# Attention with post-norm layer: the value matmuls of a key tile in one issue of 512 columns instead of two of 256

## The diff under test

The values of a key tile are issued in one piece of 512 columns in the odd step 2kt + 3, for every key tile; the even steps issue no values. The wait for the exp, the count of `pv_done` per key tile and the order of the accumulation stay. After the last step, only key tile 3 of the last group is left to issue.

```diff
--- before.py
+++ after.py
@@ -836,28 +836,25 @@
                                     start=True, stop=True)
                 ins.then_inc(st_ready, 1)
 
-            def values(g, q, kt, part):
+            def values(g, q, kt):
 
 
                 opens, closes = q % 2 == 0 and kt == 0, q % 2 == 1 and kt == 3
-                n0, n1 = (0, T) if opens or closes else (T // 2 * part, T // 2 * part + T // 2)
-                if part == 0:
-                    pe.wait_ge(exp_done, 8 * g + 2 * kt + 2)
-                elif n1 - n0 == T:
+                pe.wait_ge(exp_done, 8 * g + 2 * kt + 2)
+                for j in range(J):
+                    ins = pe.matmul(o_ps[32 * j:32 * j + 32, :], v_slot[:, q, j, kt], probs[:, kt, j, :],
+                                    start=opens, stop=closes)
+                ins.then_inc(pv_done, 1)
+
+            def values_behind(g, q, s, first_of_all):
+
+                if s % 2 == 0:
                     return
-                for j in range(J):
-                    ins = pe.matmul(o_ps[32 * j:32 * j + 32, n0:n1], v_slot[:, q, j, kt], probs[:, kt, j, n0:n1],
-                                    start=opens, stop=closes)
-                if n1 == T:
-                    ins.then_inc(pv_done, 1)
-
-            def values_behind(g, q, s, first_of_all):
-
-                kt, part = (s // 2 - 1, 0) if s % 2 else (s // 2 - 2, 1)
+                kt = s // 2 - 1
                 if kt >= 0:
-                    values(g, q, kt, part)
+                    values(g, q, kt)
                 elif not first_of_all:
-                    values(g - 1, (q - 1) % G, kt + 4, part)
+                    values(g - 1, (q - 1) % G, kt + 4)
 
             def transpose_y(oct_i):
 
@@ -969,8 +966,7 @@
                 batch(b, False, False)
             batch(B - 1, False, True)
             pe.wait_ge(res_done, 2 * B - 2)
-            values(N - 1, G - 1, 2, 1)
-            values(N - 1, G - 1, 3, 0)
+            values(N - 1, G - 1, 3)
             transpose_y(2 * B - 1)
 
             tile = [st_ps[:, t // 2, t % 2, 0:128] for t in range(TILES)]
```

## The computation

```python
q = (x @ wq.T + bq).reshape(b, h, t, d)      # h = 16, d = 8; k and v likewise
q, k = rope(q), rope(k)                      # one rotation, that of row t
scores = einsum('bhqd,bhkd->bhqk', q, k) / sqrt(d)
p = softmax(scores, axis=-1)
o = einsum('bhqk,bhkd->bhqd', p, v)
o = o.transpose(0, 2, 1, 3).reshape(b, t, m)
x = layernorm(x + o @ wo.T + bo)
# of the 16 experts only number 1 has a gate that matters
y = relu(x @ W1[1] + b1[1]) @ W2[1] + b2[1]
out = layernorm(x + y)
```

## The kernel as it stood

| | |
|---|---|
| median of 3 runs | 304.62 us (302.77 to 304.78) |
| span of the profiled execution | 302.6 us |
| PE busy | 262.8 us (87%), 1654 matmul instructions |
| DVE busy | 210.9 us (70%) |
| ACT busy | 196.5 us (65%) |
| POOL busy | 102.9 us (34%) |
| chain that ended last, by engine | PE 69%, DVE 15%, issue 7%, ACT 3% |
| chain that ended last, by line | PE `o_ps` L849 22%, PE `s_ps` L826 18%, PE `st_ps` L835 17% |

### One profiled run, no edit

The page is one execution under the profiler, slowest core; times in us unless marked ns, Lnnn a source line. Parts: engine busy times, 40 slices in busy tenths (PEclk is TensorE's granted clock), DMA queues, the critical chain, the costliest instruction groups (busy, mean ns, idle before and its releaser), DMA issues.

```text
span 302.6 us, 5216 instructions
## 1 busy us (share of the span) xinstructions
PE 262.8 (87%) x1654; PEld 94.2 (31%) x1654; DVE 210.9 (70%) x385; ACT 196.5 (65%) x237; POOL 102.9 (34%) x198
## 2 busy tenths in 40 slices
PE   3983887949989998999899989989998999998490
PEld 2650111212223323423343234323432332342350
DVE  6898997734877887797659877967697886120414
ACT  3691932624887888777777786877587767867130
POOL 8777145140040330417050804350526106004111
PEclk9996555885999999999999999999999999999757
DMA  5689949969695000000000100000001000001001
GB/s 134 200 218 211 321 137 157 203 172 147 90 145 64 3 0 5 1 5 3 4 3 4 36 2 3 0 3 0 3 0 39 2 3 2 3 1 37 0 0 35
DMA packets 35271, 18.14 MB, mean 60 GB/s; under 512 B 15444, under 2 KB 35156, under 8 KB 35252
## 3 DMA queue, kind: packets, MB, share of 16 engines
q1 hardware_dynamic: 34820, 17.71, 29.0%
q10 hardware_dynamic: 432, 0.20, 0.2%
HBM read 9.31 MB, written 8.59 MB: 59 GB/s over the span
## 4 chain that ended last, share of the span: by engine, by line
PE 69%; DVE 15%; issue 7%; ACT 3%; DMA 1%; SPq 1%; POOL 1%; POOLq 0%; DVEq 0%; ACTq 0%
PE o_ps L849 22%; PE s_ps L826 18%; PE st_ps L835 17%; DVE neg_max L737 5%; DVE neg_max L641 2%; ACT y_raw L549 2%; PE mi_ps L892 2%; PE mi_ps L898 2%; PE mi_ps L866 2%; DMA bias_bc<-in_L_ffn_b 1%; DVE q_parts L621 1%; PE s_ps L988 1%; PE mi_ps L878 1%; DVE probs L619 1%; DVE bv_perm L610 1%
## 5 line engine op out<-in xcount | busy, mean ns | idle before, releaser
L523 ACT ACTIVATE probs<-st_ps 128x1024 f32<-128x1024 f32 x128 | 131.0, 1024 | 70.2 <-PE st_ps L835 68.7
L641 DVE TENSOR_REDUCE neg_max<-s_ps 128x1 f32<-128x512 f32 x224 | 147.3, 684 | 34.0 <-PE s_ps L826 33.2
L826 PE MATMUL s_ps<-k_slot,q_slot 93*128 93x512 bf16 x224 | 88.9, 400 | 8.7 <-issue 4.4
L849 PE MATMUL o_ps<-probs,v_slot 128*32 128x256 f32 (+1 forms) x896 | 79.9, 430 | 4.2 <-ACT y_raw L549 4.1
L835 PE MATMUL st_ps<-q_slot,k_slot 96*128 96x512 bf16 x256 | 79.8, 395 | 0.0
L826 PEld LDWEIGHTS s_ps<-k_slot,q_slot 93*128 93x128 bf16 x224 | 21.8, 97 | 74.3 <-DVE neg_max L641 51.5
L385 POOL CAST m_src<-neg_max 128x16 bf16<-128x16 f32 x16 | 3.1, 196 | 88.9 <-DVE neg_max L641 81.8
L849 PEld LDWEIGHTS o_ps<-probs,v_slot 128*32 128x32 f32 x896 | 17.9, 109 | 49.5 <-issue 40.9
L835 PEld LDWEIGHTS st_ps<-q_slot,k_slot 96*128 96x128 bf16 x256 | 25.0, 101 | 21.0 <-issue 7.9
L529 ACT COPY k_slot<-qk_all 48x512 bf16 (+1 forms) x48 | 28.9, 603 | 0.0
L399 POOL COPY q_slot<-qk_all 48x512 bf16 (+1 forms) x48 | 27.2, 606 | 0.8 <-issue 0.7
(11 more groups left out here) (109 smaller groups left out, 226.1 us busy)
## 6 DMA issues: line engine op xcount, KB each, us to landing
qk_all<-q_dram SPq DMA_DIRECT2D x3, 768.0 KB, 8.2
qk_all<-k_dram SPq DMA_DIRECT2D x3, 768.0 KB, 13.1
q_dram<-q_parts SPq DMA_DIRECT2D x4, 384.0 KB, 4.4
k_dram<-k_parts SPq DMA_DIRECT2D x4, 384.0 KB, 3.3
q_dram<-q_parts SPq DMA_DIRECT2D x12, 128.0 KB, 3.1
x_nat<-in_L_attn_x SPq DMA_DIRECT2D x4, 256.0 KB, 4.0
k_dram<-k_parts SPq DMA_DIRECT2D x4, 256.0 KB, 3.0
v_dram<-v_nat SPq DMA_DIRECT2D x4, 256.0 KB, 4.3
```

The costliest lines, as they stand in the source:

```text
L523: act.activation(probs[:, kt, 2 * p:2 * p + 2], st_ps[:, p], ACT.Exp).then_inc(exp_done, 1)
L641: dve.tensor_reduce(neg_max[:, q, m // 8, m % 8:m % 8 + 1], s_ps[:, m % 2], AX.X, ALU.max, negate=True)\
L826: pe.matmul(s_ps[:, m % 2], q_slot[0:KS, q, j, 128 * qt:128 * qt + 128], k_slot[0:KS, q, j], start=True, stop=True).then_inc(scores_ready, 1)
L849: ins = pe.matmul(o_ps[32 * j:32 * j + 32, n0:n1], v_slot[:, q, j, kt], probs[:, kt, j, n0:n1], start=opens, stop=closes)
```

## On the chip

Slower: a run takes 1.7% more time than it did.

The changed kernel takes 309.4 us (median of 4 runs, 307.47 to 312.12); the kernel before took 303.69 us beside it (302.74 to 304.78). The ratio is 1.0166, 95% interval 1.0102 to 1.023: slower by about 1.7%.

A forecast was written before the change was run, and what follows sets the result against it. TensorE was taken to set the pace in the loop over groups, with VectorE close behind. From 304.6 us, 2.5 for waits in light steps and 2 for VectorE's other work gave about 309 us, range 303.5 to 314.

The forecast's parts named there:

- VectorE's other work: Residual, statistics and normalization, partly hidden under even steps, fall on the score's path in light steps: 2 us more, three batches.
- The saving: Loop over groups: one full key tile instead of two halves saves 0.24 us of TensorE work a pair, 11.5 us over 48 pairs.
- its second part: In the light step, one change of operand type less before a score: 0.22 instead of 0.32 us.
- The wait: Light step: 0.87 us of work, but the score buffer's reuse after VectorE's maximum takes about 1.17 us, so 0.30 us idle.
- The count: Last two groups have no scores for maxima, so about 42 pairs at 0.06 us each add 2.5 us.
- The way to the other side: TensorE late to most light steps or VectorE catching up in heavy ones: half of 11.5 us kept, near 299 us.

The follow-up runs named there:

- the kernel with 384 and 128 columns: The kernel before with its split key tiles divided 384 columns in the odd step and 128 in the even, instead of 256 and 256: 307.8 us.

## Review

### Why the prediction was right

The prediction was 309 us, range 303.5 to 314, most likely slower by over 1%. Measured: 309.4 us, 1.7% slower. That the two numbers lie so close is partly luck. The sum started from 304.6 us, the median of three runs, while the median of the kernel before with its fourth run is 303.69; it added 4.5 us, and the loss is 5.0 us between the means (308.76 and 303.73) and 5.7 between the medians. One of its terms, for VectorE's other work, was too small.

Below, a pair is a light step, which has no values any more, and a heavy step, which has all eight passes of a key tile. A stretch is the time from one of ScalarE's eight copies of `o_ps` to the next; the first one differs between traces by a wait for a transfer, so sums are taken from the second copy to the last.

**The main cause.** The values of a key tile, put whole into every second step, leave the other step with only 0.87 us of work for TensorE. Scores for the maxima have two buffers, and a buffer takes 1.17 us from its score over VectorE's maximum to its next score, and longer where VectorE has another job in between. TensorE waits for the difference, and that is more than the larger issue saves. From the second copy of `o_ps` to the last, the loop grew by 5.15 us (163.26 to 168.41): about 1.8 us of that is the bare wait, 0.06 us net in each of 30 pairs, and about 3.4 us falls to pairs in which VectorE has another job as well. Shown by shortening the wait: with the maximum over half of the columns (419 instead of 681 ns) in both kernels, the same change made the kernel faster, 297.13 against 302.07 us and 3.15 us over these stretches, where with the full maximum it made it slower, 309.4 against 303.69.

**The saving: right in size, its second part misnamed.** The prediction put it at 0.24 us for a pair of steps: 1.00 us for eight passes in one issue against 2 x 0.57, and 0.22 instead of 0.32 us before a score, which it called one change of operand type less. With the half maximum a pair took 2.88 us against 3.08, so 0.20 was seen. But the 0.10 us does not go with the operand type: behind float32 matmuls of full width into `mi_ps` the score takes 0.22 in the kernel before (at 179.06, and at 208.29 in the same way), and behind values, which are float32 in four blocks of 32 output partitions, 0.32 (start us, us, what):

```profile
178.47 0.59 PE mi_ps L866 x4
179.06 0.22 PE s_ps L826
...
179.93 0.57 PE o_ps L849 x8
180.50 0.32 PE s_ps L826
```

So it comes with the values; what about them costs it was not tested. The Trainium skill, Perfetto Trace Analysis, section Optimizing Tensor Performance, says "Larger matmuls are more efficient than smaller matmuls, when possible"; the trace agrees, with 1.00 against 1.14 us, and the kernel is slower all the same.

**The wait: right.** The prediction read it from a step that had no values even in the kernel before: score at 200.06 us, weights of the score for the same buffer at 201.22. In the changed kernel the same distance, 1.17 us, stands between 198.78 and 199.95, and an undisturbed pair takes 3.14 us, as the sum had it (1.17 for the light step, 0.97 + 1.00 for the heavy one), against 3.08 before. On the chain the same 3.14 us divide into 1.10 for the light step and 2.04 for the heavy one, whose first score holds the chain for 0.39 us behind the wait. The Trainium skill, Perfetto Trace Analysis, section Optimization Strategy, says that the same gap repeating on the engine that should be saturated can mean that there is not enough room for the next tile, for one by the number of buffers; the trace agrees, as a gap of this kind (0.63 us on the weight load, ended by the maximum) comes back in one pair after the other, at 196.81 and again at 199.95. A third score buffer was not tried.

**The count: right, with nothing in the last two groups.** They have no scores for maxima, and the last stretch took 21.54 us before and 21.46 after.

**VectorE's other work: the mechanism right, the term too small.** The prediction added 2 us for the residual, statistics and normalization, which the even steps of the kernel before hide under their values and a light step does not. What the 30 bare waits leave of the 5.15 us, some 3.4 us, is this work. Its size was taken too small as well, "some 4 us a batch": over one batch of the kernel before (143.55 to 201.91 us) these jobs keep VectorE busy for 5.9 us. Pair by pair in the same stretch (stretch 4), against the 0.06 us of an undisturbed pair, the pair with the normalization grew by 0.33 us, the one with the residual by 0.42 and one with a statistics instruction by 0.21. The first of these, in the chain before and then after:

```profile
178.47 0.59 PE mi_ps L866 x4
...
182.04 0.59 PE mi_ps L872 x4
```
```profile
180.12 0.60 PE mi_ps L863 x4
...
184.02 0.59 PE mi_ps L869 x4
```

It takes 3.57 us before and 3.90 after. The one with the residual takes 4.35 (185.61 to 189.96) and 4.77 (187.65 to 192.42).

Moving the residual and the four statistics instructions to the heavy steps gave back 2.47 us in the changed kernel and 0.55 us in the one before, so their place costs 1.9 us of the 3.4. The normalization stayed in a light step, and its pair took 3.90 us even then (181.52 to 185.42), 3.57 in the kernel before with the same move. That is 0.27 us more than an undisturbed pair loses, or 0.8 us over the three stretches that have it. The other 0.7 us have no run and no row that isolates them. In sum the prediction had 2.5 + 2 = 4.5 us for the whole loop, and the loop lost 5.46 us between its first and its last copy of `o_ps` (189.81 to 195.27).

**The way to the other side: did not happen.** It had TensorE come late to light steps, or VectorE catch up in the heavy ones, so that half of the saving is kept. VectorE does catch up, and then stands idle (0.61 us before the maximum at 199.21), but that does not help: the round trip begins only with the light step's own score. For an undisturbed pair it is a latency and not a throughput: in stretches 2 to 6 VectorE was busy for 109 of 147 us, and the kernel still waited for it.

**ScalarE, the other suspect, is cleared.** With half of the exp in the changed kernel the pairs of steps stayed as long (3.28 us with a statistics instruction in it, 3.29 with the full exp), and the 0.4 us that each of the stretches 2 to 6 gained came from the copy of `o_ps` behind an exp, which costs the kernel before the same.

### What to carry to other kernels

Before work is gathered from two steps into one, look for what the emptied step still has to wait for: if a buffer's round trip through another engine (here 1.17 us with two buffers) is longer than what remains in the step (0.87 us), the difference comes back as idle time, in spite of fewer instructions and a lower busy time. Here evenly spread values hid both the round trip and most of the odd jobs of VectorE; with the spread changed, moving part of those jobs to the heavy steps gave back 1.9 us. The kernel before already contained one step of the new kind, and its rows gave the price of the wait (1.17 us). They did not give the price of the odd jobs, and that is the term that came out too small.

### What the runs showed of the hardware

A float32 issue of four heads in four blocks of 32 output partitions holds the chain for 0.36 us with 128 columns, 0.57 with 256, 0.78 with 384 and 1.00 with 512: about 0.14 us fixed and 0.21 for each 128 columns, read from four sizes. Halving the columns of VectorE's maximum took it only from 681 to 419 ns, which is about 0.16 us fixed by the same reckoning (2 x 419 - 681 = 157 ns).

The difference between traces has a place. In the loop after the first batch, the same stretch of the next batch agrees within 0.1 us, while the first stretch (from the first to the second copy of `o_ps`) took from 25.79 to 32.56 us over the traces of all eight kernels. In that stretch TensorE waited for the transfer that brings the maxima's rows to `q_slot`: not at all in the kernel before (26.55 us), 0.4 us in the changed one (26.86), 3.4 us in the kernel with 384 and 128 columns (32.56) and 3.8 us in the kernel before with VectorE's work moved (31.51). The chain of waits of the latter leads back to transfers issued ahead of it on the same queue (start us, us, what):

```profile
87.64 3.49 SPq L284
...
91.17 2.94 SPq L290
...
94.98 3.17 DMA m_dram<-m_rows
...
98.17 1.61 DMA q_slot<-m_dram
```

The wait costs more than its own length, because the clock granted to TensorE falls after it. In the kernel with 384 and 128 columns the granted clock was 1.00 (2.4 GHz) from 88 to 94 us, with TensorE busy for 5.87 of 6.00 us. From 94.00 to 97.88 it was busy for 0.44 us, and from 97.88 to 103.59, though busy all the time, it was granted 0.50 (1.2 GHz); two transposed scores held the chain for 0.85 us there and for 0.43 at full clock. That these waits make up the whole spread between runs of one kernel (300.14 to 309.32 us for the kernel before) is not shown, as only the profiled runs have a trace.
